# Adjacency products of a graph kernel: four float32 slots of every group of 32 loaded from DRAM on GpSimd's queue in place of being widened on chip

## The diff under test

In groups 1 to 7 (all but the first and the two of 8 slots) the slots 7, 9, 11 and 13 are no longer widened: GpSimd issues a load of the same float32 piece from `adj` in DRAM into the ring slot, 28 loads in all, each behind the wait for the slot to be free. TensorE waits for the load in place of the widening. The other slots are dealt out anew from slot 32 on: ScalarE has 1, 3, 5, 6, 8, 10, 12 of 16 counted from the group's start, VectorE the rest.

```diff
--- before.py
+++ after.py
@@ -239,6 +239,7 @@
         xt_copied = sem("xt_copied")
         conv_act = sem("conv_act")
         conv_dve = sem("conv_dve")
+        slot_loaded = [sem(f"slot_loaded{q}") for q in range(4)]
         slot_used = sem("slot_used")
         sums_moved = sem("sums_moved")
         joined = sem("joined")
@@ -279,7 +280,20 @@
         NORM_AT = [READ_AT[m] + q for m, (g, q, c) in enumerate(CHUNKS) if GROUP_PASS[g] >= K - 2]
 
         def on_act(n):
-            return n % 16 in (1, 3, 5, 7, 9, 11, 13)
+            if n < GROUP_AT[1]:
+                return n % 16 in (1, 3, 5, 7, 9, 11, 13)
+            at = n - GROUP_AT[GROUP_OF[n]]
+            return not by_dma(n) and at % 16 in (1, 3, 5, 6, 8, 10, 12)
+
+        DMA_GROUPS = range(1, 8)
+        DMA_SLOTS = 7, 9, 11, 13
+
+        def by_dma(n):
+
+            return GROUP_OF[n] in DMA_GROUPS and n - GROUP_AT[GROUP_OF[n]] in DMA_SLOTS
+
+        def on_dve_slot(n):
+            return not on_act(n) and not by_dma(n)
 
         def slot_rows(n):
 
@@ -473,6 +487,14 @@
             chain.do(nc.gpsimd.tensor_tensor(w2_d[:, 3, :], w2_d[:, 3, :], ident[:, :], ALU.add))
             pool.sem_inc(folds_ready, 1)
 
+            adj_rows = adj.rearrange("(t p) n -> p t n", p=P)
+            for g in DMA_GROUPS:
+                for q, at in enumerate(DMA_SLOTS):
+                    n = GROUP_AT[g] + at
+                    rows, banks = slot_rows(n), GROUP_BANKS[g]
+                    wait_for_slot(pool, n)
+                    pool.dma_start(slot(n), adj_rows[:, rows[0]:rows[-1] + 1, 512 * banks[0]:512 * (banks[-1] + 1)]).then_inc(slot_loaded[q], 16)
+
         @block.scalar
         def _(act):
             chain = Chain(act, act_did, act_passed)
@@ -759,10 +781,12 @@
                         pe.wait_ge(lo_ready, j // 8 + 1)
                     if p >= 1 and j % 4 == 0:
                         pe.wait_ge(lo_ready, GROUPS + (T // 4) * (p - 1) + j // 4 + 1)
-                if on_act(n):
+                if by_dma(n):
+                    pe.wait_ge(slot_loaded[DMA_SLOTS.index(n - GROUP_AT[g])], 16 * (DMA_GROUPS.index(g) + 1))
+                elif on_act(n):
                     pe.wait_ge(conv_act, sum(on_act(m) for m in range(n + 1)))
                 else:
-                    pe.wait_ge(conv_dve, sum(not on_act(m) for m in range(n + 1)))
+                    pe.wait_ge(conv_dve, sum(on_dve_slot(m) for m in range(n + 1)))
                 for a, j in enumerate(rows):
                     for b, c in enumerate(banks):
                         last = nc.tensor.matmul(bank[c][:, :], rhs[:, j, :, :].rearrange("p e f -> p (e f)"),
@@ -1171,7 +1195,7 @@
                             x3_chunk(m, part)
                         if p == K - 1 and 0 <= part < 7:
                             out_chunk(m, part)
-                if n < ALL_SLOTS and not on_act(n):
+                if n < ALL_SLOTS and on_dve_slot(n):
                     convert(n)
 
 
```

## The program it belongs to

```python
# layers 1 and 2: a GCN layer and an attention layer over the same adj
# layer 3 (x: 4096 x 64, K = 4)
terms = [x, L @ x]
for _ in range(2, K):
    terms.append(2.0 * (L @ terms[-1]) - terms[-2])
x = _layernorm(x + einsum('kni,kio->no', stack(terms), weight))   # L is adj
# layer 4
Ax = A @ x                                                        # A is adj
x = _layernorm(x + 1.0 - 0.1 * x - 0.01 * sum(x * Ax, axis=1))
```

## The kernel as it stood

| what | value |
|---|---|
| time, median of 3 | 1131.54 us (1129.65 to 1132.31) |
| the profiled execution: its time, its span | 1134.77 us, 1133.0 us |
| busy in the whole span | PE 73%, VectorE 84%, ScalarE 80%, GpSimd 8% |
| matmuls of the slots, L768 | x1024, from 844.8 to 1123.8 us |
| widening by ScalarE, L604 | x112, mean 1910 ns |
| widening by VectorE, L1066 | x144, mean 1223 ns |
| idle of VectorE before L1066, ended by L768 | 39.2 us |
| idle of ScalarE before L604, ended by L768 | 33.1 us |
| PE bank L768 waiting for VectorE's ring L1066, from 844 us on | 2.4 us in 5 times, longest 1.3 us |
| PE bank L782 waiting for ScalarE's moved L630, from 844 us on | 0.7 us, once |
| queues | SyncE and ScalarE issue all transfers, GpSimd none |

### Profiler output for the unedited kernel

The page is one execution under the profiler, slowest core; times in us unless marked ns, Lnnn a source line. Parts: engine busy times, 40 slices in busy tenths (PEclk is TensorE's granted clock), DMA queues, the critical chain, the costliest instruction groups (busy, mean ns, idle before and its releaser), DMA issues.

```text
span 1133.0 us, 37566 instructions
## 1 busy us (share of the span) xinstructions
PE 832.5 (73%) x16888; PEld 759.6 (67%) x16888; DVE 948.4 (84%) x1055; ACT 902.4 (80%) x510; POOL 88.5 (8%) x270
## 2 busy tenths in 40 slices
PE   4666675466676666675777665767569999999996
PEld 4666664266676666675767665767548888887885
DVE  3564546689999999999999999999877777679898
ACT  3434343499999999999999997999649787977885
POOL 1444441000000000000000004010000000000000
PEclk8988987678889788888887887889859999999999
DMA  9999990410200202002010020010000000000001
GB/s 334 416 416 416 416 410 31 126 58 3 77 3 3 78 3 76 3 3 77 3 42 38 2 78 3 3 45 3 2 1 1 1 1 1 1 1 1 1 6 33
DMA packets 21885, 90.97 MB, mean 80 GB/s; under 512 B 11232, under 2 KB 11488, under 8 KB 12512
## 3 DMA queue, kind: packets, MB, share of 16 engines
q1 hardware_dynamic: 20832, 88.35, 19.9%
q10 hardware_dynamic: 896, 0.20, 0.1%
HBM read 86.31 MB, written 2.23 MB: 78 GB/s over the span
## 4 chain that ended last, share of the span: by engine, by line
DVE 35%; PE 25%; DMA 14%; issue 13%; ACT 12%; SPq 1%; DVEq 1%; ACTq 0%; POOL 0%; POOLq 0%
PE bank L768 18%; DMA big<-in_adj_dram 13%; DVE big L971 11%; DVE big L962 10%; ACT big L581 7%; ACT low L581 4%; DVE adj L823 2%; DVE ring L1066 2%; PE bank L731 2%; PE bank L782 2%; DVE low L962 1%; DVE low L941 1%; PE bank L779 1%; DVE low L950 1%; PE bank L713 1%
## 5 line engine op out<-in xcount | busy, mean ns | idle before, releaser
L581 ACT ACTIVATE big<-big,low 128x4096 fp8e4<-128x4096 f32 x108 | 394.6, 3696 | 13.1 <-PE bank L731 8.1
L731 PE MATMUL bank<-low,big 128*128 128x54 bf16 x6656 | 242.6, 197 | 149.2 <-DVE big L962 148.3
L731 PEld LDWEIGHTS bank<-low,big 128*128 128x128 fp8e4 x6656 | 223.6, 104 | 157.1 <-issue 157.0
L962 DVE TENSOR_TENSOR big<-big,adj 128x1024 int32<-128x1024 int32 x208 | 254.2, 1247 | 8.1 <-ACT big L581 5.8
L768 PE MATMUL bank<-ring,rhs 128*128 128x512 f32 x1024 | 245.2, 395 | 3.4 <-DVE ring L1066 2.4
L604 ACT ACTIVATE ring<-adj 128x2048 fp32r<-128x2048 fp8e4 x112 | 209.0, 1910 | 33.1 <-PE bank L768 33.1
L971 DVE TENSOR_SCALAR big<-big,low 128x4096 uint8<-128x4096 f32 x100 | 234.7, 2347 | 0.7 <-DVE low L988 0.7
L768 PEld LDWEIGHTS bank<-ring,rhs 128*128 128x128 f32 x1024 | 189.4, 188 | 46.4 <-DVE ring L1066 6.5
L1066 DVE CAST ring<-adj 128x2048 fp32r<-128x2048 fp8e4 x144 | 173.9, 1223 | 40.0 <-PE bank L768 39.2
L581 ACT ACTIVATE low<-big,low 128x4096 fp8e4<-128x4096 f32 x48 | 177.3, 3694 | 0.0
L739 PE MATMUL bank<-low,adj 128*128 128x54 bf16 x4096 | 174.3, 199 | 0.0
(11 more groups left out here) (132 smaller groups left out, 517.4 us busy)
## 6 DMA issues: line engine op xcount, KB each, us to landing
big<-in_adj_dram SPq DMA_DIRECT2D x64, 1024.0 KB, 12.7
big<-scratch_rows SPq DMA_DIRECT2D x7, 2048.0 KB, 8.5
big<-scratch_rows SPq DMA_DIRECT2D x4, 512.0 KB, 4.5
feat<-in_x_dram SPq DMA_DIRECT2D x2, 512.0 KB, 5.8
scratch_x<-big SPq DMA_DIRECT2D x4, 256.0 KB, 3.4
big<-scratch_x SPq DMA_DIRECT2D x1, 1024.0 KB, 5.3
out_dram<-feat SPq DMA_DIRECT2D x8, 128.0 KB, 2.0
scratch_rows<-big SPq DMA_DIRECT2D x8, 16.0 KB
```

The costliest lines, as they stand in the source:

```text
L581: nc.scalar.activation(mask[k % RING].bitcast(FP8), s_row[e], ACT.Sigmoid, bias=k_cur[:, k:k + 1], scale=STEP, saturate=False).then_inc(cm ...
L731: last = nc.tensor.matmul(bank[SUM_BANKS[e][it // PER_BANK]][:, c0:c0 + C3], m8[:, it * P:(it + 1) * P], g[:, jt, e, :, :].rearrange("p q ...
L962: v.tensor_tensor(m32, m32, a32, ALU.bitwise_and).then_inc(mask_ready, 1)
```

## Expected

The prediction took TensorE to bound the kernel where the change acts. From 1131.5 us it took 1 us off for VectorE's relief and added 0.5 us for tight ScalarE slots: 1131 us, range 1127 to 1145.

## On the chip

The kernel now needs 1.0% more time.

The kernel with the loads takes 1143.45 us (median of 4 runs, 1143.32 to 1146.3), the kernel before 1131.92 us in the same comparison. The ratio is 1.0104, with a 95% interval of 1.0086 to 1.0122: slower by 1.0%, some 12 us. The profiled execution took 1146.3 us with a span of 1144.3 us.

What follows compares the result with a forecast made beforehand.

Steps and rivals of the forecast that it cites:

- TensorE bounds the stage, so taking widenings away wins little.: Slots' stage: VectorE and ScalarE have 8 to 10 us of slack per 40 us; at most 3 to 4 us to win.
- The 1 us that the prediction took for VectorE's relief in the last 32 slots: End of the stage: VectorE loses four of nine widenings in the group of 16, one of the last 16; 1 us won.
- Two ScalarE slots in a row: Around slots 21 to 28: two ScalarE slots in a row leave it tight, about 0.5 us lost in all.
- From a slot's release to its next use: Ring slots: four slots and two or three joins stand between; 6.4 us for slots 7 and 13, 7.6 for 9 and 11.
- A lone 1 MB load lands after 5.3 us, so the loads fit by 1 us.: Loads into ring slots: 5.3 us to landing against 6.4 us of lead; 12.7 us set aside as a stream's.
- the sum: Whole kernel: 1131.5 us less 1 for VectorE's relief plus 0.5 for ScalarE's tight slots gives 1131 us.
- the strongest rival: Slots 7 and 13, seven groups: GpSimd's loads each 1 us late, 14 us, time 1145 us; slower by any way 0.32.
- The strongest way to slower: GpSimd's queue issues later than SyncE's: landing after 7.4 us, 14 us lost, 1145 us; chance of slower overall 0.32.

## Afterwards

### Why the kernel got slower, and where the prediction failed

The main cause: the four 1 MB loads of a group (the 32 slots of one half of the columns in one product) are issued within 8.4 us and keep the 16 DMA engines busy for 12.3 us, so they overlap, and the later ones land after TensorE has reached their slots. The load of slot 13 landed 7.9 to 8.3 us after the slot came free, where TensorE comes back to it after 6.2 us. With only slots 7 and 13 loaded, so that no load overlaps another, slot 13's load landed within 5.7 to 6.3 us and the kernel took 1132.8 us, against 1132.5 us for the kernel before beside it. With all four loads at half the bytes it took 1133.6 us. With all four at full size it took 1143.5 us, and the kernel before 1131.9 us in that comparison.

Point by point:

- *TensorE bounds the stage, so taking widenings away wins little.* Right. With each load cut to half its columns, so that none was late, VectorE had 34 us less to do and the time didn't move (ratio 1.0001, interval 0.9985 to 1.0017). The 1 us that the prediction took for VectorE's relief in the last 32 slots was not seen: they took 39.2 us in that kernel, against 38.4 us before, each in one profiled execution.
- *Two ScalarE slots in a row, by the new split of the slots, cost about 0.5 us.* Not measurable: with the new split and no loads the kernel took 1132.8 us, ratio 0.9999 (0.9984 to 1.0013).
- *From a slot's release to its next use there are 6.4 us for slots 7 and 13, 7.6 us for 9 and 11.* Nearly right for the groups of 32: 6.1 to 6.2 and 7.5 us. Wrong for the group of 16, whose joins (the small matmuls between slots that finish a bank of the group before) belong to the last product and are shorter: there the leads are 5.2, 6.1, 6.1 and 5.3 us. Even its first load, with none before it, was late: it landed 6.4 us after the release. That group took 21.6 us in place of 18.2, and with slots 7 and 13 alone still 20.5.
- *A lone 1 MB load lands after 5.3 us, so the loads fit by 1 us.* This is the step that failed. The 5.3 us were a single transfer with no other in flight; that the loads would overlap was in neither term, neither the sum nor the price of the strongest rival. The same rows had 12.7 us for loads in a stream, and the prediction set it aside as another case. The kernel is between them: 7.1 us at the median, up to 8.1. The trace of the kernel before allowed a warning: the first layer's loads moved at about 416 GB/s (the profile's row is below), which is 2.5 us for 1 MB (an estimate from that rate), while the slots of the first two loads come free only 1.8 us apart. It would not have given the size: a load of the changed kernel kept the engines busy for 3.1 us, and the later issues are 3.2 and 3.4 us apart. The row, 40 slices of 28.3 us over the whole span of the kernel before:

```profile
GB/s 334 416 416 416 416 410 31 126 58 3 77 3 3 78 3 76 3 3 77 3 42 38 2 78 3 3 45 3 2 1 1 1 1 1 1 1 1 1 6 33
```

- *The strongest way to slower: GpSimd's queue issues loads later than SyncE's, they land after 7.4 us, slots 7 and 13 are each 1 us late, the time is 1145.* Close in landing (7.1 us) and in time (1143.5), wrong in its cause: GpSimd's queue lands a lone load after 5.6 us. Slot 7 was on time in four of the six groups of 32 and 0.1 us late in the others, slot 13 late by 1.7 to 2.1 us. So it is luck that the range reaches as far as the measured time.

How the sum comes out, in the profiled executions, group by group (0 to 6 have 32 slots, 7 has 16, 8 and 9 have 8 each; 1 to 7 have loads). Against the kernel with the new split and no load, groups 1 to 7 are longer by 4.0, 2.0, 1.9, 1.8, 0.8, 0.4 and 2.7 us, 13.7 us in all. Groups 2 to 4 are slot 13's lateness of 1.7 to 1.9 us, in whatever slot of 9, 11 and 13 it was first met, and 0.1 us to start again. In groups 5 and 6 TensorE waited 2 us at slots 19 to 24 without the loads as well, where VectorE is busy almost throughout (in group 5 for 13.8 of 14 us); the wait is 1.5 us shorter when TensorE comes there late, so only 0.4 to 0.8 us of the lateness is left. Group 8 gives 2.1 us back, 1.5 of it at one slot where TensorE had waited 1.3 us for a widening by VectorE. Group 0, before any load, is 0.8 us longer, as the clock rose later in it. Together that is 12.5 us, and the stage is 12.6 us longer. The medians of these two kernels, of different comparisons, are 10.6 us apart (1143.5 and 1132.8): the profiled execution with the loads was 2.9 us above the other three.

Group 1 lost twice as much as groups 2 to 4, mostly because the clock fell. After TensorE had stood idle for 1.95 us up to 893.1, its granted clock was at the lower level (1.2 GHz, 0.5 in the records) from 894.5 to 897.9 us. A window of the kernel after (PE, PEld, DVE, ACT and POOL busy us with instructions, PEclk, DMA share, GB/s):

```profile
894.00:898.00 4.00, 4.00 (x12) 3.12 (x11) 1.68 (x3) 1.91 (x1) 0.00 (x0) 0.57 0.00 0
```

Slots 14 to 16 took 1.39, 1.71 and 1.23 us there in place of 0.91, 1.6 us more in all. In the other groups, where TensorE's longest wait for a load was 1.0 to 1.5 us, the clock stayed at 2.4 GHz. So lateness can cost more than the wait, but it was 1.6 of 14 us here, in one profiled execution; whether it fell in the other three isn't on record.

### What to carry to other kernels

When a load is to replace work on chip, compare two times: from the buffer's release to its next use, and from issue to landing with the other loads in flight. The second is not the landing time of a lone transfer. Add up the time that all loads issued in the stretch keep the DMA engines busy (3.1 us for 1 MB here), and see whether the last one still fits. That sum is a lower bound: for the first group with loads it gives a landing 6.5 us after slot 13's release (an estimate: the first issue at 876.8 us, plus the 2.2 us by which a lone load's 5.6 us to landing exceed its 3.4 us of busy engines, plus 12.3 us, less the release at 884.8 us). The lead was 6.2 us, so it warns, but the load took 8.3 us. The engines didn't finish together, 14.4 us for 12.3 us of work; why they don't, no run shows.

Relieving an engine at a place where it waits for the bounding one won nothing measurable. Look instead where the relieved engine is busy while the bounding engine waits. Here the widenings were taken from slots where VectorE had idle time, and TensorE's 2 us of waiting came later in the group, where VectorE was busy for 13.8 of 14 us as before. Whether relief there would win those 2 us was not tried.

### What the runs showed that was not expected

- A lone 1 MB load of GpSimd's queue landed 5.6 us after issue (14 loads, 5.3 to 5.9). Half a megabyte landed after 4.3 us where no load was before it (the first of each group, 7 loads, 4.2 to 4.6), and after 4.8 us over all 28: halving the bytes saved 1.3 us of 5.6. The Trainium skill, in DMA: Bandwidth & Descriptors, section Anatomy of one DMA — SWDGE (gpsimd) path, gives 2.0 us plus the bytes at 436 GB/s for this path, which would be 4.4 and 3.2 us, an estimate from the page. The measured landings of lone loads are 1.2 and 1.1 us later, and here they decide.
- Loads of 29 MB in the stage, 123 GB/s from 880 to 920 us, left TensorE's own pace untouched: 3.19 us for two slots and a join with and without them.
- A relief of 34 us on an engine that is 84% busy over the whole span changed nothing that could be measured, and the share over the span gave no hint of it: the windows of the stage did. TensorE was busy for 40.00 of 40 us around 900, and where it did wait, from 1026 to 1040 us, the relief took nothing from VectorE's 13.8 us of work.
